# Products of the second half one unit later, and the key mix ahead of the output's scaling, in a two-attention kernel

**Profiler page.** The page is one execution under the profiler, slowest core; times in us unless marked ns, Lnnn a source line. Parts: engine busy times, 40 slices in busy tenths (PEclk is TensorE's granted clock), DMA queues, the critical chain, the costliest instruction groups (busy, mean ns, idle before and its releaser), DMA issues.

```text
span 530.2 us, 11554 instructions
## 1 busy us (share of the span) xinstructions
PE 483.2 (91%) x4423; PEld 189.1 (36%) x4423; DVE 387.8 (73%) x1072; ACT 422.9 (80%) x488; POOL 315.5 (60%) x365
## 2 busy tenths in 40 slices
PE   9789999989999999899999988998898889889895
PEld 7522233323333233233322333333333333334344
DVE  3557787887768878877787686868686868676676
ACT  3389998989989889898898887878687867767852
POOL 5654565785666747856574476767675757363311
PEclk9899999999999999999999999999899999999999
DMA  6832032230231312403301111121212121210000
GB/s 254 251 115 74 30 125 46 81 108 14 101 100 52 123 26 85 117 1 120 80 34 39 21 62 32 61 52 62 51 61 52 61 52 61 53 42 22 11 21 23
DMA packets 62778, 36.81 MB, mean 69 GB/s; under 512 B 33120, under 2 KB 59904, under 8 KB 62592
## 3 DMA queue, kind: packets, MB, share of 16 engines
q1 hardware_dynamic: 61328, 34.98, 21.7%
q10 hardware_dynamic: 1392, 1.05, 0.6%
HBM read 9.40 MB, written 5.64 MB: 28 GB/s over the span
## 4 chain that ended last, share of the span: by engine, by line
PE 46%; DVE 15%; POOL 10%; ACT 10%; SPq 7%; DMA 7%; issue 4%; ACTq 1%; DVEq 0%; POOLq 0%
PE o_bank L1012 18%; ACT probs L806 9%; POOL post_normed L545 5%; PE scores L952 4%; PE scores L955 4%; DMA pre_xt<-turned_dram 4%; PE aux_bank L896 3%; PE aux_bank L917 3%; DVE scores L1127 3%; SPq L611 2%; SPq L617 2%; SPq L586 2%; DMA keys_dram<-key_parts 2%; PE aux_bank L925 2%; PE aux_bank L922 2%
## 5 line engine op out<-in xcount | busy, mean ns | idle before, releaser
L806 ACT ACTIVATE probs<-scores 128x1024 f32<-128x1024 f32 (+1 forms) x448 | 404.6, 967 | 83.5 <-DVE scores L1127 67.1
L1127 DVE TENSOR_TENSOR scores<-scores,pack_fold 128x256 f32<-128x256 f32 x256 | 106.2, 426 | 54.9 <-PE scores L955 52.8
L1012 PE MATMUL o_bank<-probs,v_heads 128*32 128x512 f32 x1024 | 136.4, 604 | 4.3 <-DVE o_blocks L1214 4.3
L1012 PE MATMUL o_bank<-probs,v_shared 128*32 128x512 f32 (+3 forms) x1024 | 89.5, 445 | 0.0
L955 PE MATMUL scores<-stack 32*128 32x256 f16 (+3 forms) x512 | 66.4, 298 | 3.2 <-DMA stack<-parts 2.7
L968 PE MATMUL scores<-stack 32*128 32x256 f16 (+3 forms) x512 | 44.9, 305 | 13.4 <-ACT probs L806 12.3
L1127 DVE TENSOR_TENSOR scores<-scores,pack_rest 128x256 f32<-128x256 f32 x128 | 50.5, 422 | 9.0 <-PE scores L968 8.1
L952 PEld LDWEIGHTS scores<-stack 32*128 32x128 f16 x384 | 16.4, 91 | 103.4 <-ACT probs L806 91.4
L689 POOL TENSOR_TENSOR residual<-gated,residual 128x512 f32<-128x512 f32 x15 | 19.3, 1287 | 55.7 <-DVE gated L1266 55.7
L952 PE MATMUL scores<-stack 32*128 32x256 f16 (+2 forms) x384 | 47.8, 278 | 3.1 <-ACT probs L806 2.8
L545 POOL TENSOR_SCALAR pre_normed<-residual,pre_moments,pre_rstd 128x128 f32<-128x128 f32 x60 | 48.1, 812 | 2.6 <-POOL pre_rstd L670 2.5
(11 more groups left out here) (163 smaller groups left out, 661.0 us busy)
## 6 DMA issues: line engine op xcount, KB each, us to landing
stack<-parts SPq DMA_DIRECT2D x154, 128.0 KB, 2.1
turned_dram<-blocks_turned SPq DMA_DIRECT2D x13, 256.0 KB, 2.2
pre_xt<-turned_dram SPq DMA_DIRECT2D x52, 64.0 KB, 2.6
pack_rest<-pack_rest_dram SPq DMA_DIRECT2D x1, 1821.0 KB, 10.1
out_dram<-residual SPq DMA_DIRECT2D x7, 256.0 KB, 2.3
stack<-keys_dram SPq DMA_DIRECT2D x32, 32.0 KB
stack<-parts ACTq DMA_DIRECT2D x6, 128.0 KB, 2.6
pack_fold<-pack_fold_dram SPq DMA_DIRECT2D x1, 576.0 KB, 6.0
```

What stands on the lines that cost most here:

```text
L806: act.activation(dst, src, ACT.Exp, scale=scale / (LIFT * LIFT)).then_inc(exp_done, 1)
L1012: last = pe.matmul(o_bank[32 * j:32 * j + 32, q0:S], v, probs[:, g % 4, j, col:col + S - q0], start=first, stop=final and kt == 3)
L1127: dve.tensor_tensor(blocks, blocks, table_ap(table, 2), op).then_inc(diag_done, 1)
```

**Timings so far.**

| what | value |
| --- | --- |
| median of 3 runs | 532.88 us (530.51 to 532.96) |
| profiled execution | 531.96 us, span 530.2 us |
| PE (TensorE matmuls) busy | 483.2 us, 91% |
| ACT (ScalarE) busy | 422.9 us, 80% |
| DVE (VectorE) busy | 387.8 us, 73% |
| POOL (GpSimd) busy | 315.5 us, 60% |
| PE matmuls of the products, L1012 | 225.9 us in two groups of 1024 |
| ACT exponentials, L806 | 404.6 us, 448 of them, 967 ns each |

**Computes.**

```python
def attention_a(x):                       # 16 heads of 8
    q, k, v = x @ Wq, x @ Wk, x @ Wv
    latent = (k + v) @ W_down_kv
    k, v = latent @ W_up_k, latent @ W_up_v
    scores = clip(q k^T * scale) * exp(-0.0001 * |i - j|)
    return softmax(scores) v @ Wo

def ffn(x):
    x_prev = x shifted down by one token
    xr = mu_r * x + (1 - mu_r) * x_prev
    xk = mu_k * x + (1 - mu_k) * x_prev
    return sigmoid(xr @ W_r.T) * (square(relu(xk @ W_k.T)) @ W_v.T)

x = x + attention_a(layernorm(x))
x = x + ffn(layernorm(x))
x = x + attention_b(layernorm(x))         # rotary, causal
x = x + ffn(layernorm(x))
```

**Change tried.** In unit 10 of a job of A, the products that would run there (the first of the second half) are no longer issued. In unit 11 they run between the two score pairs, and that unit's own products run behind its second pair. In jobs 1 to 7, VectorE makes the shifted part of the key mix right after it has copied the transposed input, in unit 10; before, GpSimd made it in jobs 1 to 6, and VectorE in unit 11 of job 7. The key mix moves ahead of the second diagonal of unit 11, and the scaling of the output, which stood there, moves behind that diagonal. GpSimd goes on making the shifted part of the other mix in jobs 1 to 6.

```diff
--- before.py
+++ after.py
@@ -748,7 +748,6 @@
                     split(n, KP, "k")
                     split(n, KM, "k")
                     if n:
-                        scale_previous(pool, n, 0)
                         scale_previous(pool, n, 1)
                     square(n + 1)
                 elif nxt:
@@ -1053,11 +1052,15 @@
                     steps = [(name, halves) for at, name, halves in aux_steps(n) if at == u]
                     if kind_of(n) == "A":
 
+
+                        late, caught_up = u == 10, u == 11
                         scores_a(n, u, 0)
-                        if steps:
+                        if caught_up:
+                            behind(g - 1)
+                        elif steps and not late:
                             behind(g)
                         scores_a(n, u, 1)
-                        if not steps:
+                        if caught_up or not (steps or late):
                             behind(g)
                     else:
                         scores_b(n, u)
@@ -1332,7 +1335,7 @@
                     if u == 10:
                         read_norms(n)
                     if u == 11:
-                        scale_o(n, 0)
+                        mix(n, 0)
                     diagonal(n, u, 1)
                     if u == 0 and n == 1:
                         copy_turned(n, "pre")
@@ -1356,10 +1359,9 @@
                         take_o(n, 0)
                     if u == 10:
                         copy_turned(n, "post")
+                        scale_previous(dve, n, 0)
                     if u == 11:
-                        if nxt == "B":
-                            scale_previous(dve, n, 0)
-                        mix(n, 0)
+                        scale_o(n, 0)
                     if u == 12:
                         if nxt == "B":
                             scale_previous(dve, n, 1)
```

**After the run.** About level: a run takes 0.5% more time than it did.

The changed kernel took 533.75 us (median of 20 runs) against 531.76 us for the kernel before beside it. The medians differ by 2.0 us, 0.4%; the ratio, which is estimated over all runs but one slow one (593.11 us, mean granted clock 0.743), is 1.005, interval 1.0029 to 1.007. So the change made the kernel slower by about half a per cent. Twelve further runs, beside 23 of the kernel before, gave 1.0043 (1.0015 to 1.0072).

The account below looks back on a forecast made before the run. TensorE was taken as the limit, busy 33.41 of 35 us in a middle first-attention job. Seven jobs losing 0.8 us and the first winning about 0.6 us sum near zero: 532.8 us, range 529.0 to 536.0.

Parts of the forecast that it names:

- both waits go: Attention A: TensorE's waits for the turned output bank (4.3 us in eight) and key mix (5.2 us in seven) vanish; bound 9.5 us.
- a new wait before the transposes: TensorE's transposes wait until VectorE has read the norms from their bank, starting at 146.33 instead of 146.75.
- seven jobs lose 0.12 us each: In seven first-attention jobs ffn_k starts at 151.29, 0.12 us later than before; together they lose 0.8 us.
- TensorE now idles there: Ahead of the transposes TensorE idles until VectorE has read the norms; the transposes still start 0.42 us earlier.
- The schedule's sum: Transposes at 146.33, plus 3.62 without the wait, plus 1.34 for postponed products and split score pairs: ffn_k at 151.29.
- the mix no longer holds ffn_k: At the ffn_k matmul: the key mix, about a microsecond earlier, no longer delays its start.
- The price named for the slower side: VectorE delivers the next decay blocks 0.5 us later in seven jobs, exponentials pass it on: 536.4 us; slower had chance 0.26.
- The first job's gain of 0.6 us: The first job, with no transposes in that place, wins about its 0.6 us wait for the output bank.

**Why the prediction was wrong.**

The prediction said 532.8 us, no change, at 46%: both waits go, a new wait before the transposes takes their place, and seven jobs lose 0.12 us each. The kernel became 0.5% slower, about 2 us.

- **Main cause.** TensorE's clock falls to half, 1.2 GHz, in some jobs right after the new wait. In the profiled execution that happened in two of seven jobs: products of 1.06 us took 1.66 and 1.85 us, and such a job took 36.18 us where a job without a fall took 34.76, so a fall costs 1.42 us. Over attention A that is +2.0 us net, and the span grew by 1.7. In four traces that had the 0.9 us wait for the norms (the changed kernel twice, the postponed products alone, and the changed kernel with idle matmuls added at its start) the clock fell in 2, 2, 2 and 1 of the seven jobs 1 to 7, each time within 0.4 us of the start of the postponed products. In four that had not (the kernel before, the new place of the mix and the scaling alone, the wait filled with idle matmuls, the norms read earlier) it fell in none of 28. The mean granted clock over the executions of each kernel goes the same way: 0.986 to 0.988 with the wait (the changed kernel twice, the postponed products alone), 0.993 to 0.996 without it. With the idle matmuls at the start it was 0.994 in spite of the wait, but there the fall at 19 us, ahead of job 1, was gone and attention B had none.
- **That it is the clock and not the schedule** was shown by filling the wait with three idle matmuls in each job: the transposes came no earlier, and jobs 1 to 6 took 34.76 to 34.81 us at full clock. That kernel's whole time, 526.32 us against 530.0 for the kernel before, is not all due to that: attention B became some 5 us shorter too, which the same 21 idle matmuls also did at the kernel's start. With VectorE reading the norms one place earlier, and no matmul added, the wait and the falls went as well: jobs 1 to 6 took 34.62 to 34.67 us, and the kernel 527.24 us, a ratio of 0.9953.
- **The step that failed** is "TensorE now idles there", counted as lost time and nothing else. Before, the first products of the second half stood between the two score pairs of that unit. In job 3 they started at 145.43, 1.55 us after the ones before them had ended:

```profile
142.81 1.07 PE L1012 MATMUL o_bank<-probs,v_heads 128*32 128x512 f32 x8
```

  With the change this stretch is 3.28 us long (145.07 to 148.35), and in it stand only short score and norms matmuls, the wait of 0.88 us and the transposes. The sum had no term for the clock after that, though the profile's page shows the clock as a row of its own. What the runs put in that place is 1.42 us for each fall, twice in the profiled execution.
- **The wait's length alone does not make a fall.** The kernel before waited 0.80 us for the mix in seven jobs, and with the new place of the mix alone TensorE waited 0.97 us for an exponential; behind neither did the clock fall in jobs 1 to 7. In those places the stretch without products or feed-forward matmuls was 1.1 and 1.6 us. With the norms read earlier the postponed products came after 2.35 us without a wait, and it did not fall either.
- **The schedule's sum was close.** +0.12 us per job was forecast; jobs without a fall came out at -0.14 (34.76 against 34.90), a gain of 0.8 us over six. The transposes came 0.51 us earlier in the job (forecast 0.42), and from them to ffn_k, the first feed-forward matmul, it took 4.86 us (forecast 4.96). That the mix no longer holds ffn_k was right.
- **The price named for the slower side**, VectorE delivering late, was the wrong mechanism for the whole change: TensorE's waits for score slots in attention A were 2.5 us, 2.8 before. It was right for half of it: with the mix and its scaling in their new places and nothing else, jobs took 35.27 us, 0.37 more than before, at full clock, because TensorE waited 0.97 us for an exponential. The postponed products alone made a fall-free job 0.30 us shorter, and brought the falls. So the outcome on the slower side, for which the prediction had a chance of 0.26, came by a path that it did not name.
- **The first job's gain of 0.6 us** did not come. The eight waits for the output bank, 4.3 us in all, are seven of 0.59 us in jobs 1 to 7 and one of 0.20 us in the first job, at 59.18 us and not in the place that the change touches. That one is there after the change too, and the second job starts at 62.34 us, before at 62.27.

The Trainium skill, "TensorE: Matmul & The Clock Gate", section "What's actually happening", says that the clock passes either in full or by half; the trace agrees, with 1.00 and 0.51 in windows of 3.40 us. The Trainium skill, same page, section "A second HAM failure mode: psum-queue depth-cycling", tells of another kernel in which frequent short idle spells between groups of matmuls made the clock swing. The falls behind a wait of 0.88 us agree with that; the waits of 0.80 and 0.97 us that brought none show that not every such spell does it. The Trainium skill, same page, section "What's actually happening", also says that the gate's timing runs freely and doesn't start anew with a kernel; that fits falls in jobs 1 and 4 of one execution and 3 and 6 of another, behind the same order of work.

Left open: what decides which jobs fall, and whether the change alters the number of falls in attention B (none in one trace of the changed kernel, three in the other, two before).

**What to carry to other kernels.**

When a change moves heavy matmuls away from a place where TensorE waits, ask what the clock does behind that wait, not only how long it is: look at the granted clock of a window just behind it in every repetition of the stage, since the same wait cost nothing beyond its length in five repetitions here and 1.42 us more in two. Read a repeated stage by its period, with and without the event, before explaining the total. A short fill of idle matmuls in the wait tells a clock loss from a schedule loss without moving the schedule of that stage; read it by the stage's own period, since the fill can change another stage, as it did here by some 5 us.

**What the runs showed of the hardware that was not expected.**

Twenty-one idle matmuls, in the jobs of attention A or in the first 25 us, made attention B and the end 4 to 5 us shorter (220.4 and 220.9 us against 225.2 in the changed kernel), though B's code is the same. In the six traces without them that stretch took 223.3 to 228.0 us. The waits of TensorE in attention B of the changed kernel (305 to 500 us; who waited for whom: us in total, times, longest) begin with these; in both kernels with the added matmuls the second one is missing:

```profile
PE scores L967 <- ACT probs L805: 10.9, 22, 0.8
PE aux_bank L895 <- DMA pre_xt<-turned_dram: 4.9, 6, 1.1
```

With them the input that is read back from DRAM no longer came late, and these 4.9 us are about what B gained. The clock is not the reason: until the last 3 us it did not fall in B in either of the two traces, but nor did it in this trace of the changed kernel. Why the added instructions do this was not tried.
